# Turning the unit rows of a similarity kernel: PE transposes of float32 rows against one DMA transpose a tile of a two-part f16 row

## The chip, the cores and the metric

The kernel runs on one core of one Trainium2 chip. The metric is the device time of one execution in microseconds (us); lower is better. The profile's span is the time from the first to the last instruction of one profiled execution.

## The reference

The input x has 4 batches of 1024 rows (tokens) of 256 columns. Each row is normed to xn. Two branches of xn are added to x:

```
out      = gelu(xn);  out_norm = out / max(|out|, 1e-12)
sim      = out_norm @ out_norm.T                 (within a batch, earlier rows only)
gate     = 1 - alpha + alpha * exp(-tau * mix(max over earlier rows of sim, out_norm @ ema))
branch 1 = out * gate
x_mixed  = three-tap mix of xn along the rows
h        = x_mixed @ W1[p] + b1[p] for 9 paths;  scores = tanh(x_mixed @ Wo1 + bo1) @ Wo2 + bo2
branch 2 = layernorm(xn + (h @ W2[p] + b2[p] of the path with the highest score)) * gamma + beta
result   = x + branch 1 + branch 2
```

## The kernel before

The program is written per engine: each engine runs one fixed list of instructions in order, and semaphores tie the lists together. A batch is 8 tiles of 128 rows (`NT`), and the expert branch goes by groups of 4 tiles (`GT`), 8 groups in all (group G has the batch G // 2). Matmuls run in f16 as a high part and a low part of each operand (high x high, high x low, low x high), so every operand of a matmul has to be split.

The order of each engine's list comes from a table. `PLAN`, `FIRST` (first batch or group) and `LAST` (last one) give every step a start and a step width, in units of an eighth of a batch, counted from the batch's own start; `order` (L116) sorts all steps of an engine by that number, and `run` (L406) issues them. So a number moves a step within its engine's list, and never by time. `SETUP` steps stand once in the list.

The steps that the change touches are these. DVE is the vector engine, ACT the scalar engine, POOL the GpSimd engine, PE the matrix engine, and SP issues the DMAs.

- `unit` (L658, ACT) scales a tile of gelu rows `out_sb` by 1/norm (`rnorm`) into `unit_st`, one of 4 buffers of 128x256 float32.
- `unit_turn` (L1079, PE) turns the two 128x128 halves of `unit_st` into a bank of PSUM. The three banks `shortP` are used in turn by five kinds of short product (`SHORT`, L165), so each of them waits for the user three places earlier (`short_free`).
- `unit_hi` (L666, ACT) casts the bank to the f16 high part in `uT`, and `unit_lo` (L870, DVE) subtracts that from the bank and writes the f16 low part. `uT` has the columns of a batch along its free axis, twice buffered by batch.
- `ema_dot` and `sim` (L1087, L1099, PE) are the matmuls on `uT`; `sim_max` (L896, DVE) takes the row maxima.

The one-hot shares are the other path on SP. `argmax` (L927, DVE, six small steps) finds the path of each row, `pick` (PE) turns it into a bank, `keep_pick` (ACT) copies that to SBUF, `share` (L473, SP) stores it to DRAM, `fetch` (L481, SP) reads it back spread over partitions as masks, and `fetch_tail` (L491, SP) reads it for `tB`. `masked` (L952, DVE) waits for the masks at its first step (the instruction at L964), and everything of the expert branch follows: `high` on ACT, `low` on POOL, `expert` on PE, `residual` (L985) on DVE.

At the start, `tap_max` and `w_max` (L759, L789, DVE) take maxima of weights, and POOL reduces them over the partitions with PARTITION_ALL_REDUCE (L546, L550). The ordinary POOL operations around them are the powers `invert` (L536), `ema_norm` (L540, L542) and `invert_ss` (L569), and `mix_lo` (L575), the low part of the mixed rows, of which the first matmul of the router needs two. The DVE step `tap_max` waits for all seven small loads.

Of the kernel before, what the change touches and what calls it, by code (L numbers as in the profile page):

```python
# [28 lines left out]
P = 128  # L29
# [9 lines left out]

    row_stats=(-14.45, 0.2), variance=(-13.3, 0.35), invert=(-15.91, 0.7), shift=(-10.61, 0.6),  # L40
    norm=(-9.6, 0.4), transpose=(-8.15, 0.45), gelu=(-8.75, 0.4), square=(-8.75, 0.45), keep_x=(-7.85, 0.5),
    bound_ss=(-5, 0.31), invert_ss=(-5.69, 0.6), tap0=(-5.73, 0.75), tap1=(-5.55, 0.95), tap2=(-4.94, 0.8),
    mix_hi=(-3.6, 0.7), mix_lo=(-3.65, 0.5), unit=(-2.96, 0.2), unit_turn=(-2.9, 0.3), unit_hi=(-2.66, 0.35),
    unit_lo=(-2.75, 0.3),

    inv=(-0.89, 0), ema_dot=(3.4, 0), ema_sum=(4.55, 0), sim=(0.2, 0.65), sim_max=(0.75, 0.65),
    familiar=(8.54, 0), exponent=(7.5, 0), gate=(9, 0),

    router=(-2.55, 0), tanh=(-2.04, 0), keep_h8=(-0.87, 0), scores=(-2.05, 0), argmax=(-1.89, 0.005),
    pick=(-1.74, 0), keep_pick=(-1.4, 0), hidden=(-0.84, 0.75), masked=(-0.45, 0.7), high=(-0.11, 0.75),  # L50
    low=(-0.2, 0.6), low8=(1, 0), expert=(3.5, 0.7), residual=(3.5, 0.85), z_stats=(3.7, 1.05), z_var=(7.5, 0),
    z_invert=(7.3, 0), z_shift=(8.59, 0), affine=(8.7, 0.6), times_gamma=(8.75, 0.55), plus_beta=(9.45, 0.35),
    gated=(9.6, 0.05), final=(10.25, 0.2), share=(-3.91, 0), fetch=(-1.81, 0), fetch_tail=(-0.59, 0),
# [7 lines left out]

    row_stats=(-23.75, 0.1), variance=(-22.83, 0.05), invert=(-25.62, 0.1), shift=(-22, 0.6),
    norm=(-21.5, 0.55), transpose=(-19.36, 0.15), gelu=(-19.4, 0.7), square=(-17.15, 0.6), keep_x=(-19.1, 0.65),
    bound_ss=(-11.15, 0.45), invert_ss=(-11.21, 0.7), tap0=(-12.05, 0.7), tap1=(-8.9, 0.5), tap2=(-7.71, 0.9),
    mix_hi=(-7.6, 0.6), mix_lo=(-9.53, 0.45), unit=(-9.19, 0.35), unit_turn=(-16.35, 1.3),
    unit_hi=(-8.21, 0.25), unit_lo=(-7.25, 0.25),

    inv=(-2.29, 0), ema_dot=(0.07, 0), ema_sum=(-0.35, 0), sim=(-2.35, 0.55), sim_max=(-2.65, 0.6),
    familiar=(6.68, 0), exponent=(7.6, 0), gate=(8.75, 0),

    router=(-7.1, 0), tanh=(-5.94, 0), keep_h8=(-5.05, 0), scores=(-2.95, 0), argmax=(-4.85, 0.25),
    pick=(-1.71, 0), keep_pick=(-5.19, 0), hidden=(-0.49, 0.5), masked=(-0.35, 0.6), high=(0.54, 0.55),
    low=(-5.93, 1.3), expert=(3.15, 0.8), residual=(3.25, 1.05), z_stats=(3.51, 1.05), z_var=(7.2, 0),
    z_invert=(7.07, 0), z_shift=(8.13, 0), affine=(8.65, 0.45), times_gamma=(8.19, 0.4), plus_beta=(8.55, 0.8),
    gated=(9.41, 0.1), final=(11, 0.25), share=(-11.37, 0), fetch=(-5.51, 0), fetch_tail=(-1.8, 0),
# [4 lines left out]

    row_stats=(-15.45, 0.1), variance=(-13.2, 0.4), invert=(-13.16, 0.4), shift=(-10.61, 0.8), norm=(-8.8, 0.3),
    transpose=(-7.95, 0.4), gelu=(-7.9, 0.4), square=(-7.75, 0.45), keep_x=(-7.6, 0.45), bound_ss=(-3.89, 0.35),
    invert_ss=(-4.31, 0.6), tap0=(-5.4, 0.6), tap1=(-5.25, 0.65), tap2=(-4.81, 0.6), mix_hi=(-4.2, 0.65),
    mix_lo=(-5.15, 1.25), unit=(-2.84, 0.35), unit_turn=(-2.32, 0.4), unit_hi=(-1.99, 0.35),
    unit_lo=(-1.85, 0.4),

    inv=(-1.07, 0), ema_dot=(3.2, 0), ema_sum=(3.35, 0), sim=(0.4, 0.65), sim_max=(0.95, 0.6),
    familiar=(7.78, 0), exponent=(8.09, 0), gate=(8.6, 0),

    router=(-3.99, 0), tanh=(-4.06, 0), keep_h8=(-3.05, 0), scores=(-3.55, 0), argmax=(-2.65, 0.05),  # L90
    pick=(-2.01, 0), keep_pick=(-1.34, 0), hidden=(-1.4, 0.55), masked=(-0.81, 0.4), high=(-0.66, 0.35),
    low=(-1.3, 0.75), low8=(0.1, 0), expert=(8.04, 0.95), residual=(4, 0.95), z_stats=(4.19, 1.45),
    z_var=(8.8, 0), z_invert=(8.48, 0), z_shift=(12.96, 0), affine=(11.52, 1.3), times_gamma=(18.35, 1.1),
    plus_beta=(19.5, 2), gated=(14.21, 1.35), final=(26.25, 2.7), share=(-4.52, 0), fetch=(-4.28, 0),
# [1106 lines left out]
```

## Time and profile before

| | us |
|---|---|
| median of 3 runs | 279.18 (276.13 to 281.72) |
| span of the profiled execution | 277.5 |

The page and the trace give the span of the profiled execution and no further time of it; the median of the three runs stands 1.7 us above that span. In the rows below, a line of the grouped view gives the source line, engine, operation, output and input, shape and count; behind the bar the busy time and the mean of one; behind the second bar the idle time of the engine just before them, with what ended it. PEld is the weight load of PE.

### The profile page before, as it was taken

Reading aid. Unit: us, or ns where it says so; the run is one execution under the profiler, and the core shown is the slowest. Engines: PE = TensorE matmul, PEld = TensorE weight load, DVE = VectorE, ACT = ScalarE, POOL = GpSimd, SP = SyncE. Lnnn points to the kernel's source line nnn. Section 1 sums busy time; section 2 is a strip of 40 time slices with the busy share of each in tenths; the row PEclk is TensorE's granted clock in tenths of the full one; section 3 lists DMA queues with packets and bytes.
Section 4 is the critical chain, followed back from the end, with each engine's and each line's share of the span. In section 5 each row is a group of like instructions: output and inputs, shape, how many; then the busy total and the mean of one; then the engine's idle time right before and its main releaser. Section 6 shows DMA issues by size and latency. Waiting matters only on the chain. (4 is left out here: it accounts for less than half of the span.)

```text
span 277.5 us, 4372 instructions
## 1 busy us (share of the span) xinstructions
PE 199.6 (72%) x1360; PEld 126.9 (46%) x1360; DVE 224.3 (81%) x559; ACT 140.3 (51%) x335; POOL 162.9 (59%) x175
## 2 busy tenths in 40 slices
PE   0320005899699768997998699998969999797420
PEld 0210002555465446663765376665535766473310
DVE  4432836856999996999999999999996896879876
ACT  1374019377674763966486339665635541340220
POOL 3202023410947735274899647789967479579882
PEclk9999999999999997997999799999998999999985
DMA  5679200021013004000320060041005104201022
GB/s 152 134 140 355 75 0 1 0 67 35 1 38 65 0 7 95 1 2 13 106 60 0 23 155 1 1 121 57 2 0 128 50 1 102 75 0 55 24 77 76
DMA packets 20955, 15.92 MB, mean 57 GB/s; under 512 B 6322, under 2 KB 20932, under 8 KB 20932
## 3 DMA queue, kind: packets, MB, share of 16 engines
q1 hardware_dynamic: 20932, 15.64, 21.4%
q8 instruction: 11, 0.18, 0.3%
q14 instruction: 12, 0.10, 0.1%
HBM read 11.17 MB, written 4.46 MB: 56 GB/s over the span
## 5 line engine op out<-in xcount | busy, mean ns | idle before, releaser
L1108 PE MATMUL simP<-uT 128*128 128x512 f16 (+3 forms) x288 | 62.0, 352 | 2.7 <-DVE smax L901 2.7
L586 POOL TENSOR_TENSOR hl<-hm,hh 128x512 f16<-128x512 f32 x32 | 41.9, 1309 | 36.3 <-ACT hh L718 36.2
L1127 PE MATMUL hP<-xmT,w1h 128*128 128x512 f16 x160 | 42.0, 385 | 2.9 <-DVE hm L969 2.1
L1108 PEld LDWEIGHTS simP<-uT 128*128 128x128 f16 x288 | 27.3, 104 | 23.0 <-issue 8.6
L1167 PE MATMUL yP<-w2h,hh 128*128 128x256 f16 x128 | 35.5, 277 | 0.0
L1168 PE MATMUL yP<-w2h,hl 128*128 128x256 f16 x128 | 35.4, 277 | 0.0
L1169 PE MATMUL yP<-w2l,hh 128*128 128x256 f16 x128 | 35.3, 276 | 0.0
L1084 PE MATMUL shortP<-ident,unit_st 128*128 128x128 f32 x64 | 14.5, 334 | 26.4 <-ACT unit_st L663 24.7
L901 DVE TENSOR_REDUCE smax<-simP 128x1 f32<-128x512 f32 (+3 forms) x48 | 26.1, 544 | 4.6 <-PE simP L1108 4.6
L723 ACT ACTIVATE z<-z,zb,zr 128x256 f32<-128x256 f32 x32 | 18.2, 593 | 22.2 <-DVE zb L1005 22.1
L599 POOL TENSOR_TENSOR z<-z,gam 128x256 f32<-128x256 f32 x30 | 24.8, 831 | 7.8 <-ACT z L723 7.8
L575 POOL TENSOR_TENSOR xmT<-mixt,xmT 128x512 f16<-128x512 f32 x16 | 20.7, 1293 | 11.3 <-ACT xmT L689 11.3
L718 ACT CAST hh<-hm 128x512 f16<-128x512 f32 x32 | 19.6, 614 | 14.9 <-DVE hm L969 14.5
L606 POOL TENSOR_TENSOR z<-z,bet 128x256 f32<-128x256 f32 x30 | 25.0, 836 | 0.5
L663 ACT ACTIVATE unit_st<-out_sb,rnorm 128x256 f32<-128x256 f32 x32 | 15.8, 507 | 17.9 <-POOL rnorm L569 17.8
L969 DVE SCALAR_TENSOR_TENSOR hm<-hP,b1n,mask_sb 128x512 f32<-128x512 f32 x32 | 23.6, 737 | 0.9 <-PE hP L1127 0.9
L1127 PE MATMUL hP<-xmT,w1l 128*128 128x512 f16 x80 | 24.3, 385 | 0.0
L1076 PE MATMUL shortP<-ident,xn_st 128*128 128x128 f32 x64 | 13.7, 321 | 14.6 <-DVE xn_st L861 14.6
L1021 DVE SCALAR_TENSOR_TENSOR out_sb<-out_sb,gate,x_sb 128x256 f32<-128x256 f32 x32 | 24.1, 795 | 0.0
L1127 PEld LDWEIGHTS hP<-xmT,w1h 128*128 128x128 f16 x160 | 15.3, 99 | 17.8 <-DVE hm L969 3.0
L1084 PEld LDWEIGHTS shortP<-ident,unit_st 128*128 128x128 f32 x64 | 8.5, 165 | 31.3 <-ACT unit_st L663 28.1
L640 ACT ACTIVATE out_sb<-xn_st 128x256 f32<-128x256 f32 x32 | 13.2, 413 | 11.9 <-DVE xn_st L861 11.9
(145 smaller groups left out, 446.5 us busy)
## 6 DMA issues: line engine op xcount, KB each, us to landing
mask_sb<-onehots SPq DMA_DIRECT2D x16, 256.0 KB, 3.9
out<-out_sb SPq DMA_DIRECT2D x14, 256.0 KB, 2.8
x_sb<-in_L_attn_x SPq DMA_DIRECT2D x3, 1024.0 KB, 10.4
x_sb<-in_L_attn_x SPq DMA_DIRECT2D x4, 256.0 KB, 3.4
w1s<-in_L_ffn_W SPq DMA_DIRECT2D x2, 288.0 KB, 4.7
w2s<-in_L_ffn_W SPq DMA_DIRECT2D x1, 512.0 KB
...
```

Source lines behind the costliest of these rows:

```text
L586: nc.gpsimd.tensor_tensor(hl[:, g, q - 1], hm[:, m % 4], hh[:, g, q - 1], ALU.subtract).then_inc(lo_done, 1)
L599: nc.gpsimd.tensor_tensor(z[:, g, i], z[:, g, i], gam[:, :], ALU.mult).then_inc(w_gamma, 1)
L606: nc.gpsimd.tensor_tensor(z[:, g, i], z[:, g, i], bet[:, :], ALU.add).then_inc(w_affine, 1)
L901: nc.vector.reduce_max(smax[:, t, lo // 4:lo // 4 + 1], simP[q % 2][:, 0:(hi - lo) * P], AX.X).then_inc(sim_free, 1)
L969: stt(hm[:, m % 4], hP[H % 2][:, :], b1n[:, q - 1:q], mask_sb[:, g, q - 1], ALU.add, ALU.mult).then_inc(hm_done, 1)
L1021: stt(out_sb[:, b, t], out_sb[:, b, t], gate[:, b, t:t + 1], x_sb[:, b, t], ALU.mult, ALU.add).then_inc(gated, 1)
L1084: last = nc.tensor.transpose(rows[:, k], unit_st[:, t % 4, k * P:(k + 1) * P], ident[:, :])
L1108: last = mm(bank[:, 0:w], u[:, i * KD + k, t * P:(t + 1) * P], u[:, j * KD + k, lo * P:hi * P], start=(n == 0), stop=(n == len(terms) - 1))
L1127: last = mm(hP[H % 2][:, :], (w1h, w1l)[i][:, k, cols], xmT[:, b % 2, j * KD + k, g * GW:(g + 1) * GW], start=(n == 0), stop=(n == len(ter ...
L1167: mm(yP[:, :], hh[:, g, j, cols], w2h[:, j], start=False, stop=False)
L1168: mm(yP[:, :], hl[:, g, j, cols], w2h[:, j], start=False, stop=False)
L1169: last = mm(yP[:, :], hh[:, g, j, cols], w2l[:, j], start=False, stop=(j == NJ - 1))
```

## The change

The rows are split before they are turned. `unit_st` becomes 4 buffers of 128x512 f16. `unit` on ACT writes the high part into its first half, and `unit_lo` on DVE, now a scalar_tensor_tensor on three SBUF operands, writes out * rnorm - high into its second half. `unit_turn` moves to SP as one DMA transpose of 128x512 f16 a tile, into the four blocks of `uT`. `unit_hi` is gone, and so is the use of `shortP` by `unit_turn`. A buffer of `unit_st` is free when its DMA has landed, told by one semaphore for each of the 4 buffers; `sim` and `ema_dot` wait for these.

```diff
-            unit_st = sb("unit_st", [P, 4, D])
+            unit_st = sb("unit_st", [P, 4, 2 * D], F16)
...
-    SHORT = in_order(("transpose", "unit_turn", "scores", "ema_dot", "pick"))
+    SHORT = in_order(("transpose", "scores", "ema_dot", "pick"))
...
+            def unit_turn(n, t):
+                sp.wait_ge(ul_ready, NT * n + t + 1)
+                if t == 0:
+                    need(sp, sim_ready, NP * (n - 1))
+                    need(sp, ema_ready, n - 1)
+                sp.dma_start_transpose(uT[:, n % 2, :, t * P:(t + 1) * P],
+                                       unit_st[:, t % 4]).then_inc(tu_done[t % 4], 16)
...
-                need(act, tu_done, X - 3)
-                nc.scalar.activation(unit_st[:, t % 4], out_sb[:, n, t], ACT.Copy,
+                need(act, tu_done[t % 4], 16 * (X // 4))
+                nc.scalar.activation(unit_st[:, t % 4, 0:D], out_sb[:, n, t], ACT.Copy,
                                      scale=rnorm[:, n % 2, t:t + 1]).then_inc(unit_ready, 1)
-
-            def unit_hi(n, t):
...
-                dve.wait_ge(uh_ready, NT * n + t + 1)
-                u = uT[:, n % 2, :, t * P:(t + 1) * P]
-                tt(u[:, KD:2 * KD], rows_in(short("unit_turn", n, t)), u[:, 0:KD], ALU.subtract).then_inc(ue_done, 1)
+                dve.wait_ge(unit_ready, NT * n + t + 1)
+                stt(unit_st[:, t % 4, D:2 * D], out_sb[:, n, t], rnorm[:, n % 2, t:t + 1], unit_st[:, t % 4, 0:D],
+                    ALU.mult, ALU.subtract).then_inc(ul_ready, 1)
...
-                pe.wait_ge(ue_done, NT * b + t + 1)
+                for lane in range(4):
+                    need(pe, tu_done[lane], 16 * (NT // 4 * b + (t - lane + 4) // 4))
```

Nearly all numbers of the three tables change as well, so every list of instructions is reordered. Two lines of `PLAN` show the kind:

```diff
-    share=(-3.91, 0), fetch=(-1.81, 0), fetch_tail=(-0.59, 0), tap_max=(-22.75, 0), w_max=(-11.3, 0)
+    share=(-1.29, 0), fetch=(-1.1, 0), fetch_tail=(-0.38, 0), tap_max=(-23.43, 0), w_max=(-8.41, 0)
```

DVE's list at the very start, before (L834 and L842 are the row statistics, L847 the variance that POOL waits for, L762 and L764 `tap_max`, L853 and L861 the norm):

```order
L834 BN_STATS stats<-x_sb 128x6 x8
L842 BN_AGGR mv<-stats 128x2 x4
L847 TENSOR_SCALAR var_e<-mv 128x4
L842 BN_AGGR mv<-stats 128x2 x4
L847 TENSOR_SCALAR var_e<-mv 128x4
L762 TENSOR_REDUCE kabs<-kmix 128x2
L764 TENSOR_REDUCE amax<-kabs 128x1
```

The same stretch of DVE's list now:

```order
L822 BN_STATS stats<-x_sb 128x6 x8
L750 TENSOR_REDUCE kabs<-kmix 128x2
L752 TENSOR_REDUCE amax<-kabs 128x1
L830 BN_AGGR mv<-stats 128x2 x4
L835 TENSOR_SCALAR var_e<-mv 128x4
L830 BN_AGGR mv<-stats 128x2 x4
L835 TENSOR_SCALAR var_e<-mv 128x4
```

`tap_max`, with its wait for the small loads, now stands ahead of the variance.

POOL's list at the start, before (from the first reduction over partitions to the low parts of the mixed rows; an ISA row is the loading of code that goes with a change between the two kinds of operation):

```order
L546 ISA
L546 ISA gmax<-amax 128x1
L540 ISA
L540 TENSOR_TENSOR knobs_e<-e_base,knobs 128x3
L542 TENSOR_TENSOR ema_n<-ema_n,mhalf 128x1
L550 ISA
L550 ISA gmax<-amax 128x5
L569 ISA
L569 TENSOR_TENSOR rnorm<-ss_b,mhalf 128x4 x2
L575 TENSOR_TENSOR xmT<-mixt,xmT 128x512 x4
```

The same stretch of POOL's list now:

```order
L542 ISA
L542 ISA gmax<-amax 128x1
L536 ISA
L536 TENSOR_TENSOR knobs_e<-e_base,knobs 128x3
L538 TENSOR_TENSOR ema_n<-ema_n,mhalf 128x1
L565 TENSOR_TENSOR rnorm<-ss_b,mhalf 128x4 x2
L546 ISA
L546 ISA gmax<-amax 128x5
L571 ISA
L571 TENSOR_TENSOR xmT<-mixt,xmT 128x512 x2
```

The powers `rnorm` moved ahead of the second reduction; the number of code loads is the same.

SP's list where the first batch ends and the second begins, before (the share, fetches and tails of two groups):

```order
L479 DMA onehots<-ohT 32x512
L487 DMA mask_sb<-onehots 64x4x512 x2
L489 DMA mask<-onehots 64x512
L496 DMA tB<-onehots 32x512 x2
L479 DMA onehots<-ohT 32x512
L487 DMA mask_sb<-onehots 64x4x512 x2
L489 DMA mask<-onehots 64x512
L496 DMA tB<-onehots 32x512 x2
```

The same place of SP's list now:

```order
L467 DMA onehots<-ohT 32x512
L475 DMA mask_sb<-onehots 64x4x512 x2
L477 DMA mask<-onehots 64x512
L484 DMA tB<-onehots 32x512 x2
L491 DMA_TRANSPOSE uT<-unit_st 128x4x128 x6
L467 DMA onehots<-ohT 32x512
L475 DMA mask_sb<-onehots 64x4x512 x2
L477 DMA mask<-onehots 64x512
L491 DMA_TRANSPOSE uT<-unit_st 128x4x128 x2
L484 DMA tB<-onehots 32x512 x2
```

Six of a batch's eight transposes now stand ahead of the share of the batch's first group, two behind its fetch.

## Rows read from the trace of the kernel before

**Rows 1.** The page, busy time, share of the span and instructions of PE and DVE.

```profile
PE 199.6 (72%) x1360; PEld 126.9 (46%) x1360; DVE 224.3 (81%) x559; ACT 140.3 (51%) x335; POOL 162.9 (59%) x175
```

**Rows 2.** Busy time by stretch, from 60 us on, with the granted clock.

```profile
60.00:278.00 218.00, 180.73 (x1287) 115.71 (x1285) 192.54 (x442) 115.38 (x271) 147.83 (x139) 0.95 0.17 46
```

**Rows 3.** What DVE waited for from 60 us on: us in total, times, longest.

```profile
DVE hm L964 <- DMA mask<-onehots: 6.3, 5, 2.4
DVE z L985 <- PE yP L1169: 4.1, 5, 2.3
DVE smax L901 <- PE simP L1108: 2.3, 2, 1.4
DVE ems L894 <- PE shortP L1095: 2.3, 1, 2.3
```

**Rows 4.** Grouped view by shape, the three operations that turn and split a tile.

```profile
L1084 PE MATMUL shortP<-ident,unit_st 128*128 128x128 f32 x64 | 14.5, 334 | 26.4 <-ACT unit_st L663 24.7 <-DVE uT L873 1.5 <-ACT ohT L707 0.2
...
L873 DVE TENSOR_TENSOR uT<-shortP,uT 128x256 f16<-128x256 f32 x32 | 13.2, 413 | 5.8 <-ACT uT L671 5.8
...
L671 ACT CAST uT<-shortP 128x256 f16<-128x256 f32 x32 | 11.6, 367 | 10.8 <-PE shortP L1084 10.7
```

**Rows 5.** One line's durations (ns, min/median/max): DVE operations with a PSUM or two SBUF inputs.

```profile
L873 DVE TENSOR_TENSOR uT<-shortP,uT x32: 399/412/425, 42.3 to 220.7; 128x256 f16<-128x256 f32 x32
...
L985 DVE SCALAR_TENSOR_TENSOR z<-x_sb,inv,yP x32: 455/468/482, 83.4 to 265.5; 128x256 f32<-128x256 f32 x32
...
L1021 DVE SCALAR_TENSOR_TENSOR out_sb<-out_sb,gate,x_sb x32: 468/675/1406, 120.5 to 270.2; 128x256 f32<-128x256 f32 x32
...
L884 DVE SCALAR_TENSOR_TENSOR mixt<-xnT,kmix_s,mixt x16: 729/743/1560, 35.8 to 195.5; 128x512 f32<-128x512 f32 x16
```

**Rows 6.** Grouped view of DVE from 60 us on, operations with two SBUF inputs.

```profile
L1021 DVE SCALAR_TENSOR_TENSOR out_sb<-out_sb,gate,x_sb 128x256 f32<-128x256 f32 x32 | 24.1, 795 | 0.0
...
L884 DVE SCALAR_TENSOR_TENSOR mixt<-xnT,kmix_s,mixt 128x512 f32<-128x512 f32 x12 | 12.8, 1068 | 0.0
...
L878 DVE SCALAR_TENSOR_TENSOR mixt<-xnT,kmix_s,mixt 128x512 f32<-128x512 f32 x12 | 10.8, 903 | 0.0
```

**Rows 7.** Timeline of POOL in the first 50 us: start, duration, and idle time before.

```profile
7.68 2.03 POOL L536 TENSOR_TENSOR rstd<-var_e,mhalf 128x4 f32<-128x4 f32 x2 [3.97 <-DVE var_e L847]
15.67 0.38 POOL L546 PARTITION_ALL_REDUCE gmax<-amax  x1 [5.96 <-issue]
24.66 0.90 POOL L540 TENSOR_TENSOR knobs_e<-e_base,knobs 128x3 f32<-128x3 f32 x1 [8.61 <-issue]
...
32.33 0.39 POOL L550 PARTITION_ALL_REDUCE gmax<-amax  x1 [6.24 <-issue]
39.56 2.05 POOL L569 TENSOR_TENSOR rnorm<-ss_b,mhalf 128x4 f32<-128x4 f32 x2 [6.84 <-issue]
...
47.53 1.16 POOL L575 TENSOR_TENSOR xmT<-mixt,xmT 128x512 f16<-128x512 f32 x1 [2.13 <-ACT xmT L689]
```

**Rows 8.** Timeline of DVE: the first variance, and the wait for the small loads.

```profile
7.03 0.36 DVE L842 BATCH_NORM_AGGREGATE mv<-stats 128x2 f32<-128x6 f32 x4
...
10.20 0.16 DVE L762 TENSOR_REDUCE kabs<-kmix 128x2 f32<-128x6 f32 x1 [2.12 <-DMA ema_col<-in_L_attn_ema_out]
```

**Rows 9.** Timeline of PE: the first matmuls of the router.

```profile
48.91 1.91 PE L1127 MATMUL hP<-xmT,w1h 128*128 128x512 f16 x4
```

**Rows 10.** DMA issues: count, KB each, median us from issue to landing.

```profile
x_sb<-in_L_attn_x SPq DMA_DIRECT2D x3, 1024.0 KB, 10.4
x_sb<-in_L_attn_x SPq DMA_DIRECT2D x4, 256.0 KB, 3.4
...
out<-out_sb SPq DMA_DIRECT2D x4, 128.0 KB, 1.8
```

**Rows 11.** Timeline of DVE: the first and the last of the second batch's eight low parts.

```profile
93.92 0.42 DVE L873 TENSOR_TENSOR uT<-shortP,uT 128x256 f16<-128x256 f32 x1
...
107.93 0.42 DVE L873 TENSOR_TENSOR uT<-shortP,uT 128x256 f16<-128x256 f32 x1
```

More of the change, by code:

```diff
@@ L38 @@
 PLAN = dict(
[L40 to L53, printed above, removed]
@@ new lines @@
+    mix_hi=(-3.61, 0.7), mix_lo=(-3.63, 1.06), unit=(-3.22, 0.24), unit_turn=(-2.81, 0.3), unit_lo=(-3.3, 0.27),
+    inv=(-0.35, 0), ema_dot=(4.22, 0), ema_sum=(7.12, 0), sim=(0.2, 0.65), sim_max=(0.75, 0.65),
+    familiar=(8.6, 0), exponent=(8.73, 0), gate=(9, 0), router=(-2.55, 0), tanh=(-2.04, 0), keep_h8=(-0.87, 0),
+    scores=(-2.35, 0), argmax=(-1.89, 0.005), pick=(-1.74, 0), keep_pick=(-1.27, 0), hidden=(-1, 0.75),
+    masked=(-0.45, 0.7), high=(-0.11, 0.75), low=(-0.2, 0.6), low8=(0.76, 0), expert=(3.5, 0.7),
@@ L60 @@
     PLAN,
[L62 to L75, printed above, removed]
+    row_stats=(-26.65, 0.09), variance=(-22.21, 0), invert=(-27.41, 0), shift=(-22, 0.01), norm=(-21.2, 1.07),
@@ new lines @@
+    transpose=(-19.36, 0.15), gelu=(-20.8, 1.02), square=(-14.93, 0.6), keep_x=(-19.58, 0.65),
+    bound_ss=(-11.15, 0.45), invert_ss=(-11.62, 0.7), tap0=(-12.05, 0.7), tap1=(-9.53, 0.79), tap2=(-7.71, 0.91),
+    mix_hi=(-7.6, 0.6), mix_lo=(-8.07, 0.45), unit=(-9.62, 0.35), unit_turn=(-9.5, 0.3), unit_lo=(-8.67, 0.37),
+    inv=(-0.99, 0), ema_dot=(0.07, 0), ema_sum=(-0.15, 0), sim=(-2.35, 0.55), sim_max=(-2.65, 0.6),
+    familiar=(4.5, 0), exponent=(7.26, 0), gate=(9.27, 0), router=(-5.87, 0), tanh=(-6.82, 0), keep_h8=(-3.26, 0),
@@ new lines @@
+    scores=(-3.57, 0), argmax=(-4.19, 0.25), pick=(-1.78, 0), keep_pick=(-5.19, 0), hidden=(-0.49, 0.5),
+    masked=(-0.35, 0.6), high=(0.54, 0.55), low=(-5.49, 1.3), low8=(1.98, 0), expert=(3.68, 0.8),
+    residual=(3.25, 1.05), z_stats=(3.51, 1.19), z_var=(7.5, 0), z_invert=(7.61, 0), z_shift=(8.08, 0),
+    affine=(8.65, 0.45), times_gamma=(7.72, 0.4), plus_beta=(8.55, 0.7), gated=(10.34, 0.1), final=(11, 0.26),
+    share=(-1.33, 0), fetch=(-0.84, 0), fetch_tail=(-1, 0), ema_norm=(-14.94, 0), tap_max=(-22.75, 0),
@@ L79 @@
     PLAN,
[L81 to L94, printed above, removed]
@@ L95 @@
-    fetch_tail=(-3.9, 0),
+    row_stats=(-17.95, 0.12), variance=(-14.39, 0.44), invert=(-13.16, 0.4), shift=(-9.79, 0.8), norm=(-8.8, 0.3),
+    transpose=(-7.86, 0.4), gelu=(-8.1, 0.4), square=(-7.75, 0.45), keep_x=(-7.6, 0.45), bound_ss=(-5.26, 0.61),
+    invert_ss=(-4.31, 0.6), tap0=(-5.61, 0.6), tap1=(-5.44, 0.67), tap2=(-4.81, 0.6), mix_hi=(-4.52, 0.65),
+    mix_lo=(-5.39, 1.25), unit=(-3.05, 0.35), unit_turn=(-2.32, 0.4), unit_lo=(-2.29, 0.4), inv=(-10.16, 0),
+    ema_dot=(3.48, 0), ema_sum=(3.35, 0), sim=(0.4, 0.65), sim_max=(0.95, 0.6), familiar=(7.91, 0),
@@ new lines @@
+    exponent=(7.85, 0), gate=(8.91, 0), router=(-3.99, 0), tanh=(-4.38, 0), keep_h8=(-3.69, 0), scores=(-3.62, 0),
+    argmax=(-2.65, 0.13), pick=(-1.67, 0), keep_pick=(-1.15, 0), hidden=(-1.4, 0.55), masked=(-0.81, 0.39),
+    high=(-0.04, 0.36), low=(-1.3, 0.75), low8=(0.1, 0), expert=(9.55, 0.95), residual=(3.99, 0.95),
+    z_stats=(4.07, 1.45), z_var=(8.8, 0), z_invert=(9.29, 0), z_shift=(15.77, 0), affine=(11.52, 1.3),
+    times_gamma=(18.52, 1.1), plus_beta=(25.7, 2), gated=(14.28, 1.35), final=(26.25, 2.82), share=(-1.27, 0),
@@ L1077, in transpose @@
                 last.then_inc(tx_done, 1)
-            def unit_turn(n, t):
-                pe.wait_ge(unit_ready, NT * n + t + 1)
-                short_free("unit_turn", n, t)
-                rows = rows_in(short("unit_turn", n, t))
-                for k in range(KD):
-                    last = nc.tensor.transpose(rows[:, k], unit_st[:, t % 4, k * P:(k + 1) * P], ident[:, :])
-                last.then_inc(tu_done, 1)
             def ema_dot(b):
                 u = uT[:, b % 2]
-                pe.wait_ge(ue_done, NT * b + NT)
+                for lane in range(4):
+                    pe.wait_ge(tu_done[lane], 16 * NT // 4 * (b + 1))
                 pe.wait_ge(ema_split, 1)
```

40 lines of the change are left out of this document (21 added, 19 removed).

## The prediction

> **What bounds the kernel now.** I read the page's busy times first, then the busy time by stretch, then what DVE waited for, and only then single lines. The page has DVE at 81% of the span, PE at 72%, and the others lower [rows 1]. The average hides two stages. In the first 60 us the kernel starts up, and DVE is busy for 224.3 - 192.5 = 31.8 us of it. From 60 us on DVE is busy for 192.5 of 218 us, that is 88% [rows 1, 2]. PE has 180.7 us there, but it is in nobody's way for most of it: all that DVE waited for from PE in that stage is 4.1 + 2.3 + 2.3 = 8.7 us, and for the masks 6.3 us [rows 2, 3]. So from 60 us on the kernel is as long as DVE's list plus some 15 us of named waits and the rest in small gaps. What PE or ACT is spared counts only through those waits; what DVE is given counts nearly in full.
>
> **The start.** Here the long chain is POOL's, which changes three times and back between ordinary operations and reductions over partitions; each change shows as 6 to 8.6 us in which POOL waits for nothing that the profile shows [rows 7]. The number of changes stays, but two things move.
> First, the variance now stands behind the DVE step that waited for the small loads until 10.20; before, the variance was begun at 7.03 and POOL started at 7.68, 0.65 later [rows 7, 8]. Now it begins near 10.5, and POOL's two powers start near 11.2 and end at 13.2 (2.03).
> Second, `rnorm` comes ahead of the second reduction. So the chain reads, with the idle times of the rows: 13.2 + 5.96 + 0.38 = 19.6 (first reduction), + 8.61 = 28.2, + 1.4 for the two small powers (24.66 to 32.33 less the 6.24 of the next change) = 29.6, + 2.05 = 31.7 (rnorm), + 6.24 + 0.39 = 38.3 (second reduction), + 6.84 = 45.1, and two low parts of 1.16 each = 47.4 [rows 7]. Before, the second low part ended at 47.53 + 1.16 = 48.7 and the router started at 48.91, 0.2 later [rows 7, 9]. It now starts near 47.6: -1.3 us. What hides the eight new transposes here is this chain: rnorm is there at 31.7, 16 us ahead of the router. If their landing is slow, that cover is thin, because ACT issues six `unit` steps in a row, the fifth of which waits for the first DMA, and the high parts of the weights stand behind them; I keep 5 us above nothing as the far end (-3 to +5).
>
> **DVE's low part.** The step was a subtraction from PSUM of 0.413 us, 32 times, and it hardly varies, 399 to 425 ns [rows 4, 5]. Now it reads `out_sb` and `unit_st`, both in SBUF. Its form undisturbed is that of L985, a scalar_tensor_tensor of the same 256 columns that reads PSUM for one input: 0.468 us, 455 to 482 ns, and of L1021's shortest, 468 ns [rows 5]. But L1021, with two SBUF inputs, takes 795 ns in the mean and up to 1406 [rows 5, 6]. The taps, in the same stretches of the list as the low parts, stand between: L884 has 1068 ns from 60 us on against a median of 743, L878 903 against the same 743 (it has the same size), so 0.325 and 0.16 us above, 0.24 in the mean [rows 5, 6]. I take 0.47 + 0.24 = 0.71 us, which is 0.30 more than now. Of the 32, 24 lie in the stage that DVE bounds: 24 x 0.30 = +7.2 us. The ends are 24 x 0.055 = +1.3 (never disturbed) and 24 x 0.38 = +9.2 (as dear as L1021). The eight of the first batch fall into DVE's idle time and cost nothing.
> The Trainium skill says why (SBUF - State Buffer, "SBUF: two separate sides"): DVE and GpSimd share a pair of ports under an exclusive lock, which a DVE operation with two SBUF inputs needs against a GpSimd operation that reads SBUF, and the loser waits for the whole instruction. By that rule the old low part, with one SBUF input, never met the lock and the new one does; the spread of L1021 beside the flat L873 agrees [rows 5].
>
> **PE and ACT are spared.** 64 matmuls of 334 ns that overlap to 14.5 us go from PE, 48 of them from 60 us on, about 10.9 us; ACT loses 32 casts of 367 ns, 11.6 us [rows 4]. `unit_turn` also leaves the ring of three PSUM banks, so `transpose`, `scores` and `pick` no longer wait for its low parts. Neither engine bounds the stage, so all this can give back is DVE's waits: of the 8.7 us for PE and of the 6.3 for masks [rows 3]. The ends are 0 and -15.0. About 3 us of the PE waits (ems and one smax) belong to the first matmuls after the start, which a few transposes less don't shorten much. I take -5.0, mostly the expert's.
>
> **SP's queue and the masks.** 32 transposes are added and no share is dropped. In each of the last three batches six transposes stand ahead of the share. Their release is `unit_lo` on DVE, and all six low parts stand ahead of the six argmax steps, so SP has issued them when the picked row arrives; behind SP's wait nothing else is queued that is due. The cost is at most one issue in progress. I take 0. One end is -6.3, counted above already. The other is a round trip that grows at each of those three shares by what a landing of 256 KB (3.4) has over one of 128 KB (1.8), 3 x 1.6 = +5 [rows 10]; the trace has no transpose to say it better.
>
> **The buffer ring.** `unit` of tile t + 4 waits until the DMA of tile t has landed. Each round is 0.5 (unit), 0.7 (low part), 0.5 (issue) and the landing, L. In the second batch the eight low parts of before were spread over 107.93 - 93.92 = 14.0 us, 2.0 us a tile, so four tiles give 8.0 us [rows 11]. The ring is free while L stays under 8.0 - 1.7 = 6.3 us. For L, 128 KB lands after 1.8, 256 KB after 3.4 and 1 MB after 10.4 [rows 10]. By its size I take 3.5, and no stall: 0. At 10.4 it is 4.1 us a batch.
>
> **The sum.** 277.5 - 1.3 + 7.2 - 5.0 = 278.4 us of span. The median of the runs stood 1.7 above the span, so the forecast is 280.1 us. A measurement of this kernel can tell about 2% (5.6 us) from no change, so this is no change.
>
> **The rivals.**
> A, faster: freed PE and ACT take nearly all of DVE's waits away, the masks' too. For it: the 15.0 us are real and the tables are new throughout. Against it: the mask wait follows DVE's own argmax and a round trip through DRAM that the change leaves alone. Price: -15.0 + 3.0 of the start's waits that stay, +1.3 for undisturbed low parts, -1.3: 277.5 - 12.0 = 265.5, with 1.7 267.2 us.
> B, slower: the transposes land late and the ring of four buffers stalls ACT, and DVE at its next low part. It decides from L = 6.3 us. At L = 10.4, 4.1 us in each of four batches, 16.4: 280.1 + 16.4 = 296.5 us. For it: a transpose is four blocks and no row shows one; against it: every plain load of that size lands in under 4 us. In the Trainium skill (VectorE: DVE Perf Modes, "The three transpose paths") a 128x128 two-byte transpose takes 1309 ns by DMA, and 390 ns on TensorE. By that figure four blocks are an estimated 5.2 us, just inside the ring, and with a landing time on top just outside; no run here shows it yet.
> C, slower: the low parts are as dear as L1021 and the waits stay, since DVE's list is only longer: 277.5 - 1.3 + 9.2 = 285.4, with 1.7 287.1 us. It decides if the low part's mean is above 0.75 us. For it: POOL is busy 147.8 of these 218 us [rows 2].
>
> **How the numbers follow.** Forecast 46%, A 22%, B 17%, C 15%. A is all faster by over 2%, and the forecast's low side adds 3 points: 0.25. B and nearly all of C (12 points) are slower, with 2 points of the forecast's high side: 0.31, and 0.44 stays within 2%. The forecast's own range is 274 to 286. The range goes from 268, most of A, to 293, most of B.
>
> **What would show it.** Right: a low part of 0.65 to 0.77 us in the mean on DVE and some 7 us more of it; transposes that land in under 6 us and no wait of ACT's `unit` for a DMA; the router's first matmul near 47.6; PE's share of DVE's waits near half; mask waits as before. Wrong: DVE waiting for `unit`, mask waits of many us (SP), a router that starts after 50, or a DVE busy time that hardly grew.

## The result, and the profile after

The changed kernel takes 286.7 us in the median of its runs (284.4 to 287.7), the kernel before 278.1 us in the runs beside it: ratio 1.033, 95% interval 1.025 to 1.041. The change makes the kernel slower. The forecast was 280.1 us and no change. The time lies inside the stated range (268 to 293) but just outside the forecast's own (274 to 286), and a slower kernel had a chance of 0.31; the time of rival C (287.1 us) is what came out, though not by its mechanism, as shown below. The profiled execution has a span of 285.8 us, 8.3 more than before. Some executions of a kernel come out over 1.5% above its fastest; the ratios leave these slow ones out, and the profiled executions of new_path_old_order and low_one_column below are two of them.

The page's first part (busy us, share of the span, instructions), for the kernel after:

```profile
PE 191.6 (67%) x1296; PEld 119.5 (42%) x1296; DVE 223.9 (78%) x559; ACT 130.8 (46%) x303; POOL 157.9 (55%) x175
```

PE lost 8.0 us and ACT 9.5 against [rows 1], as the change intends. DVE is busy as long as before, 223.9 against 224.3 us, in a span that is 8.3 us longer. So the loss is idle time of DVE: 53.2 us before, 61.9 now. The same stretch as [rows 2], up to this kernel's end (columns: stretch, its length, then PE, PEld, DVE, ACT, POOL busy, granted clock, DMA share, GB/s), and what DVE waited for in it, against [rows 3]:

```profile
60.00:285.80 225.80, 178.21 (x1238) 111.07 (x1236) 191.01 (x443) 108.54 (x249) 141.85 (x139) 0.93 0.25 58
```

```profile
DVE hm L952 <- DMA mask<-onehots: 13.4, 5, 4.9
DVE z L973 <- PE yP L1149: 7.8, 8, 2.0
DVE unit_st L860 <- ACT unit_st L659: 2.0, 2, 1.4
DVE smax L889 <- PE simP L1088: 1.8, 4, 0.7
DVE hm L957 <- PE hP L1107: 1.5, 4, 0.4
```

The wait for the masks has doubled, 6.3 to 13.4 us, and the wait for the expert's rows nearly, 4.1 to 7.8. These two are 10.8 us more, and the `ems` wait of 2.3 is gone. PE has less to do and is waited for longer. That is the riddle the experiments had to solve. PE's granted clock fell as well, from 0.95 to 0.93 of full speed from 60 us on: the products of router and hidden blocks (L1107, L1127 before) take 403 ns in the mean for 379, which is part of why PE lost only 8.0 us and not the 14.5 of the transposes.

DVE's lines from 60 us on (busy, mean ns, idle before), against [rows 4, 6], and the spread of the low part over the whole span:

```profile
L1009 DVE SCALAR_TENSOR_TENSOR out_sb<-out_sb,gate,x_sb 128x256 f32<-128x256 f32 x32 | 20.1, 640 | 0.0
L860 DVE SCALAR_TENSOR_TENSOR unit_st<-out_sb,rnorm,unit_st 128x256 f16<-128x256 f32 x24 | 17.2, 715 | 2.0 <-ACT unit_st L659 2.0
...
L872 DVE SCALAR_TENSOR_TENSOR mixt<-xnT,kmix_s,mixt 128x512 f32<-128x512 f32 x12 | 9.2, 767 | 0.1
L866 DVE SCALAR_TENSOR_TENSOR mixt<-xnT,kmix_s,mixt 128x512 f32<-128x512 f32 x12 | 8.9, 739 | 0.0
```

```profile
L860 DVE SCALAR_TENSOR_TENSOR unit_st<-out_sb,rnorm,unit_st x32: 458/476/1460, 33.1 to 227.1; 128x256 f16<-128x256 f32 x32
```

The low part costs 715 ns in the 24 places that count, 0.30 us more than the 413 of before. But three other kinds of operation became cheaper: the gated rows L1009 640 ns for 795, the taps L872 767 for 1068 and L866 739 for 903. Together they give back 4.0 + 3.6 + 1.9 = 9.5 us, more than the low part's 7.2 (24 x 0.302).

Of these 24 low parts 15 take 0.46 to 0.49 us and nine take 0.74 to 1.46. Each of the nine runs beside an instruction of POOL. One pair from the timelines (start, duration), DVE's first and then POOL's:

```profile
206.31 1.46 DVE L860 SCALAR_TENSOR_TENSOR unit_st<-out_sb,rnorm,unit_st 128x256 f16<-128x256 f32 x1
```

```profile
206.33 1.16 POOL L582 TENSOR_TENSOR hl<-hm,hh 128x512 f16<-128x512 f32 x1
```

The starts are 0.02 us apart and don't show which of the two held the other up; that DVE's took 1 us more than undisturbed is what the rows give.

### The profile page after: what moved, and what is told of

It is laid out like the page before. It is cut to its first block and busy times, and to the rows that moved or that the text cites. A ratio compares the mean times of both kernels' runs of the same rounds, so it can differ in the third digit from the quotient of the medians.

```text
span 285.8 us, 4267 instructions
## 1 busy us (share of the span) xinstructions
PE 191.6 (67%) x1296; PEld 119.5 (42%) x1296; DVE 223.9 (78%) x559; ACT 130.8 (46%) x303; POOL 157.9 (55%) x175
## 5 line engine op out<-in xcount | busy, mean ns | idle before, releaser
L1107 PE MATMUL hP<-xmT,w1h 128*128 128x512 f16 x160 | 45.1, 408 | 42.6 <-POOL xmT L571 37.9
L582 POOL TENSOR_TENSOR hl<-hm,hh 128x512 f16<-128x512 f32 x32 | 37.9, 1185 | 57.7 <-ACT hh L706 57.7
L1088 PE MATMUL simP<-uT 128*128 128x512 f16 (+3 forms) x288 | 56.7, 331 | 5.3 <-DVE smax L889 5.3
L1107 PEld LDWEIGHTS hP<-xmT,w1h 128*128 128x128 f16 x160 | 15.1, 101 | 57.9 <-issue 42.7
L1088 PEld LDWEIGHTS simP<-uT 128*128 128x128 f16 x288 | 25.9, 100 | 24.7 <-issue 8.1
L571 POOL TENSOR_TENSOR xmT<-mixt,xmT 128x512 f16<-128x512 f32 x16 | 21.2, 1329 | 10.9 <-issue 7.0
L1107 PE MATMUL hP<-xmT,w1l 128*128 128x512 f16 x80 | 26.1, 411 | 0.0
L1062 PE MATMUL shortP<-ident,xn_st 128*128 128x128 f32 x64 | 13.7, 316 | 18.4 <-DVE xn_st L849 18.4
L659 ACT ACTIVATE unit_st<-out_sb,rnorm 128x256 f16<-128x256 f32 x32 | 15.1, 501 | 19.0 <-DMA uT<-unit_st 12.4
L860 DVE SCALAR_TENSOR_TENSOR unit_st<-out_sb,rnorm,unit_st 128x256 f16<-128x256 f32 x32 | 20.9, 655 | 2.0 <-ACT unit_st L659 2.0
L973 DVE SCALAR_TENSOR_TENSOR z<-x_sb,inv,yP 128x256 f32<-128x256 f32 x32 | 15.1, 471 | 8.0 <-PE yP L1149 7.8
L703 ACT CAST tB<-hm 64x512 f16<-64x512 f32 x8 | 4.9, 618 | 34.5 <-DVE hm L952 34.5
L1009 DVE SCALAR_TENSOR_TENSOR out_sb<-out_sb,gate,x_sb 128x256 f32<-128x256 f32 x32 | 20.1, 640 | 0.0
```

The costliest lines, as they stand in the source:

```text
L571: nc.gpsimd.tensor_tensor(xmT[:, n % 2, KD + k, cols], mixt[:, c], xmT[:, n % 2, k, cols], ALU.subtract).then_inc(xl_done, 1)
L582: nc.gpsimd.tensor_tensor(hl[:, g, q - 1], hm[:, m % 4], hh[:, g, q - 1], ALU.subtract).then_inc(lo_done, 1)
L1009: stt(out_sb[:, b, t], out_sb[:, b, t], gate[:, b, t:t + 1], x_sb[:, b, t], ALU.mult, ALU.add).then_inc(gated, 1)
L1088: last = mm(bank[:, 0:w], u[:, i * KD + k, t * P:(t + 1) * P], u[:, j * KD + k, lo * P:hi * P], start=(n == 0), stop=(n == len(terms) - 1))
L1107: last = mm(hP[H % 2][:, :], (w1h, w1l)[i][:, k, cols], xmT[:, b % 2, j * KD + k, g * GW:(g + 1) * GW], start=(n == 0), stop=(n == len(ter ...
```

## The experiments

Each is compared with the kernel before, run on the same chip. Ratios are time over the kernel before with 95% intervals; the kernel after stands at 1.033 [1.025, 1.041]. Gains against the kernel after are differences of medians; the experiments ran on three chips, and the kernel before had medians of 277.4 to 278.5 us beside them, so by these figures such a gain can be off by an estimated 1 us. Tables written in fewer lines shift the line numbers of some of these kernels by two.

**new_path_old_order.** The tables of before, put under the new code; only the unit steps and SP's share and fetches keep their new numbers.

```diff
-    ... every number of the kernel after
+    ... the numbers of the kernel before, but
     unit=(-3.22, 0.24), unit_turn=(-2.81, 0.3), unit_lo=(-3.3, 0.27), share=(-1.29, 0), fetch=(-1.1, 0),
```

> The changed kernel with the number tables of the kernel before for every step but the unit steps and the three steps of SP (share, fetch, fetch_tail), which keep the new numbers; nothing is left out of the computation. Theory O (the loss is made by the retuned lists, which leave less work between argmax and the masks and delay the groups): the span falls from 285.8 to 276 to 280 us, near the kernel before, and DVE's wait for the masks from 60 us on falls from 13.4 to near 6 us. Theory R (ring of four buffers) and theory D (price of the low part on DVE): the span stays within 3 us of 285.8, with ACT's waits of unit for the transposes at 8 us or more (R) and a low part of 0.65 us (both).

316.0 us, ratio 1.139 [1.130, 1.148]; nobody expected that. On SP's timeline the stores of a result stand ahead of the share, which leaves 5.7 us after its one-hots were cast at 170.21:

```profile
174.10 0.40 SPq L457 DMA_DIRECT2D out<-out_sb  x1
174.54 1.23 SPq L489 DMA_TRANSPOSE uT<-unit_st  x1
175.88 0.51 SPq L465 DMA_DIRECT2D onehots<-ohT  x1
176.49 0.38 SPq L457 DMA_DIRECT2D out<-out_sb  x1
```

I had moved the share behind the old place of `final` (group three back: 4G - 12 + 10.25 = 4G - 1.75, the share at 4G - 1.29). The mixture was unfair, and its 30.8 us of mask waits (from 60 us on, in a span of 318.3) show how dear a late share is.

**old_order_outs_behind.** The same, with `final` at the new numbers as well.

```diff
-    final=(10.25, 0.2),
+    final=(11.16, 0.15),
```

> As new_path_old_order, but the step final (on SP the stores of the result) keeps the new numbers too, since the stores of the group three back stood ahead of the share there and held it back by 5 to 6 us from the fifth group on; nothing is left out. Theory O (the retuned lists as a whole lose time against the old ones): the shares leave within 0.1 us of the cast, and the span is 276 to 282. Theory N (the old lists don't suit the new path: router, unit and low parts stand too close together there): the span stays above 290 with mask waits above 15 us.

296.9 us, ratio 1.066 [1.059, 1.073], 10 us slower than the kernel after. So the theory that the retuned lists make the loss falls in this form: the new path costs some 18 us on this mixture of the old lists with new numbers for unit steps and SP, and 10 less on the retuned ones. Its rival foresaw the span above 290 us (292.8) but mask waits above 15 us, and they are 12.4. Its page:

```profile
PE 191.9 (66%) x1296; PEld 119.2 (41%) x1296; DVE 230.8 (79%) x559; ACT 131.5 (45%) x303; POOL 162.8 (56%) x175
```

DVE is busy for 230.8 us, 6.5 more than before: with the old lists nothing pays for the dearer low part. Its router starts at 52.74, 3.8 us later than in [rows 9], and one unit step in the start holds DVE for 9.6 us.

**before_lo_from_sbuf.** The low part of the kernel before, made to read two SBUF buffers; it leaves out the right values of the low part, not the work.

```diff
-                tt(u[:, KD:2 * KD], rows_in(short("unit_turn", n, t)), u[:, 0:KD], ALU.subtract).then_inc(ue_done, 1)
+                stt(u[:, KD:2 * KD], out_sb[:, n, t].rearrange(halves, k=KD), rnorm[:, n % 2, t:t + 1],
+                    x_sb[:, n, t].rearrange(halves, k=KD), ALU.mult, ALU.subtract).then_inc(ue_done, 1)
```

> The kernel before, with all its lists, PE transposes and waits, but its low part reads two SBUF buffers (out_sb and x_sb, as a scalar_tensor_tensor) in place of the PSUM bank; the low parts' values are not those of the reference (that part of the computation is changed). Theory D: the low part's mean rises from 0.41 to 0.65 us or more, the span by 24 x 0.24 = 6 us, to 283 or more. Theory that collisions are only handed about between DVE and POOL: the low part's mean rises as far, but the other two-input instructions (the gated rows, the taps) get cheaper by as much, DVE's busy time stays within 2 us of 224, and the span within 3 us of 277.5.

283.7 us, ratio 1.024 [1.019, 1.029]: 6.3 us, for this alone. The page and the line:

```profile
PE 201.1 (71%) x1360; PEld 126.8 (45%) x1360; DVE 231.0 (82%) x559; ACT 140.2 (50%) x335; POOL 161.9 (57%) x175
...
L874 DVE SCALAR_TENSOR_TENSOR uT<-out_sb,rnorm,x_sb 128x256 f16<-128x256 f32 x32 | 21.2, 661 | 5.7 <-ACT uT L671 5.6
```

Theory D holds: 661 ns in place of 413 and DVE's busy time up by 6.7 us; only the span, up by 4.6 us to 282.1, stays under the 283 that it asked for. The handing about of collisions is small where the lists stay (L1023, the gated rows, 754 ns for 795).

**low_one_column.** The kernel after, with most of the low part taken out.

```diff
-                stt(unit_st[:, t % 4, D:2 * D], out_sb[:, n, t], rnorm[:, n % 2, t:t + 1], unit_st[:, t % 4, 0:D],
-                    ALU.mult, ALU.subtract).then_inc(ul_ready, 1)
+                W = D if NT * n + t < 4 else 1
+                stt(unit_st[:, t % 4, D:D + W], out_sb[:, n, t, 0:W], rnorm[:, n % 2, t:t + 1],
+                    unit_st[:, t % 4, 0:W], ALU.mult, ALU.subtract).then_inc(ul_ready, 1)
```

> The changed kernel, but after the first four tiles the low part is computed for one column of 256 only; the rest of the low parts keeps old values (this part of the computation is left out). DVE's list from 60 us on gets shorter by about 24 x (0.65 - 0.06) = 14 us. Theory D (DVE's list is what the span is made of): the span falls by 11 to 14 us, to 272 to 275. Theory O or R (what counts are waits for round trips of the masks and of the buffers): at least half of the 14 us comes back as waits of DVE for masks, unit or PE, and the span falls by 7 us or less, to 279 or more.

281.2 us, ratio 1.013 [1.007, 1.020]: 5.5 us less, under the 7 of theory O or R. DVE's busy time fell by only 7.6 us, to 216.3. (Its wait for the expert's rows rose from 7.8 to 11.9, but in an execution with a lower granted clock, 0.924 for 0.942, so that isn't put down to the edit.) Its low parts (the row below: ns, min/median/max) still take up to 1197 ns, 28 of them with a single column: much of what they took was never their own work.

```profile
L861 DVE SCALAR_TENSOR_TENSOR unit_st<-out_sb,rnorm,unit_st x32: 198/214/1197, 32.4 to 225.2; 128x1 f16<-128x1 f32 x28, 128x256 f16<-128x256 f32 x4
```

Even without the low part the new kernel is above the old one, so the low part is not the only loss.

**ring8.** Eight buffers for the split rows.

```diff
-        unit_st = sb("unit_st", [P, 4, 2 * D], F16)
+        unit_st = sb("unit_st", [P, 8, 2 * D], F16)
...
-                need(act, tu_done[t % 4], 16 * (X // 4))
+                need(act, tu_done[t % 8], 16 * (X // 8))
```

> The changed kernel with eight buffers and eight semaphores for the split rows in place of four, so that no unit step waits for a transpose of its own batch; nothing is left out. Theory R: ACT's 12.4 us of waits for the transposes go, and with them at least 3 us of span, to 283 us or less. Theory O or D: the waits go and reappear as waits of ACT for something else, and the span stays within 1.5 us of 285.8.

284.3 us, ratio 1.022 [1.014, 1.030]. In the kernel after ACT waited (us, times, longest):

```profile
ACT unit_st L659 <- DMA uT<-unit_st: 12.4, 7, 3.0
```

All of that is gone; the median fell by 2.4 us and the span by as much. The intervals overlap, so by itself this is likely, not shown; the theory had asked for 3 us of span. DVE's mask waits are 10.8 us for 13.4.

**mix_lo_back.** In the trace after, PE twice stands before the router of a middle batch (start, duration, idle before):

```profile
97.75 1.87 PE L1107 MATMUL hP<-xmT,w1h 128*128 128x512 f16 x4 [5.72 <-POOL xmT L571]
...
153.62 1.64 PE L1107 MATMUL hP<-xmT,w1h 128*128 128x512 f16 x4 [4.60 <-POOL xmT L571]
```

It waits for the low part of the mixed taps on POOL, whose second to fourth chunk the table moved back.

```diff
-    mix_lo=(-3.63, 1.06),
+    mix_lo=(-3.65, 0.5),
```

> The changed kernel with one pair of numbers put back: the low part of the tap mix on POOL has the step 0.5 of before in place of 1.06 in the two middle batches, so that its second to fourth chunk stand earlier on POOL; nothing is left out. Theory O1 (the late low part of the mix holds up the router and the hidden blocks of both middle batches, where PE waited 5.7 us at 97.75 and 4.6 us at 153.62): both waits go, the router's group (argmax of the third and fifth group) ends 3 us or more earlier in each, and the span falls by 4 to 8 us, to 278 to 282. Rival (the waits of PE are slack, DVE and the masks set the pace): the two waits go, the span moves by less than 1.5 us.

283.3 us, ratio 1.014 [1.008, 1.021], 3.4 us less than after in the median and 4.2 in the span (281.6), which is inside the expected 4 to 8. Both waits are gone. Argmax ends at 103.7 for 104.6 in the third group and at 159.4 for 162.0 in the fifth, less than the 3 us expected: in the third group PE now starts the router at 95.23, 2.5 us sooner, after a wait of 3.2 us for `hm` of DVE, and DVE is busy for 9.8 of the 10 us from 95 on. Theory O1 had the mechanism, and its step in the middle was too large.

One thing did not come back here, the granted clock. The stretch from 95 to 105 us in the kernels before, after and mix_lo_back (columns as above, the clock third from the end):

```profile
95.00:105.00 10.00, 6.37 (x44) 4.30 (x44) 9.71 (x22) 7.12 (x17) 4.63 (x4) 0.97 0.02 5
```

```profile
95.00:105.00 10.00, 6.39 (x19) 3.24 (x20) 7.52 (x19) 4.36 (x9) 3.78 (x3) 0.54 0.33 66
```

```profile
95.00:105.00 10.00, 8.91 (x31) 4.78 (x32) 9.83 (x23) 5.26 (x10) 5.18 (x4) 0.52 0.33 66
```

After its idle time PE works here at the lower of its two levels, 1.2 GHz in place of 2.4. The products of scores, which stand ahead of argmax, show the price (before, then after):

```profile
97.75 1.05 PE L1143 MATMUL shortP<-wo2s,sT 64*128 64x9 f32 x8
```

```profile
101.33 1.87 PE L1123 MATMUL shortP<-wo2s,sT 64*128 64x9 f32 x8 [0.86 <-ACT sT L683]
```

With the router's products (2.7 us for 1.5) that is 2.1 us ahead of the third group's argmax which no wait of a row names. Whether the idle time is what brings the clock down, and what the clock costs in the whole of the 8.6 us, was not tried.

**first_expert_back.** In the kernel before, PE turned the one-hots of the third group as soon as argmax had ended: by the timelines argmax ended at 101.86 and their cast at 102.92. In the kernel after, the last row of the first group's expert stands between them, and the cast ends 3.9 us after argmax; ACT's row:

```profile
107.94 0.57 ACT L695 CAST ohT<-shortP 32x512 f16<-32x512 f32 x1 [4.31 <-PE shortP L1131]
```

```diff
-    expert=(3.68, 0.8),
+    expert=(3.15, 0.8),
```

> The changed kernel with one pair of numbers put back: the expert of the first group is placed at 3.15 + 0.8 a row in place of 3.68 + 0.8, so that on PE its last row no longer stands between the scores and the turned one-hots (pick) of the third group; nothing is left out. Theory O2 (this row delays the share of the third group: 3.9 us from the end of argmax to the end of the cast, where before it was 1.1): the cast ends 1.1 us after argmax, the masks come 2 to 3 us earlier, and the span falls by 1.5 to 3 us, to 283 to 284.5. Rival (the group is held up later by the router's late mix anyway): the share comes 2 to 3 us earlier and the span stays within 1 us of 285.8.

284.7 us, ratio 1.021 [1.015, 1.026]; the cast now ends 1.1 us after argmax, and the masks come 1.9 us sooner. The gain is 2.0 us in the median and 3.0 in the span, both in the expected band, with intervals that just overlap.

**both_back_ring8.** The last three edits at once.

> The changed kernel with both pairs of numbers put back (the low part of the mix in the middle batches, the expert of the first group) and eight buffers for the split rows in place of four; nothing is left out. If the three losses lie behind one another, their gains add up: 2.4 (ring, measured) + 4 to 8 + 1.5 to 3, a span of 273 to 278, equal to the kernel before or below it. If they cover one another, the span is that of the best of the three alone, 279 to 282.

281.9 us, ratio 1.011 [1.006, 1.016]: 4.8 us below the kernel after, clearly, where the three gains would add up to 7.8. They partly cover one another, as expected for a span of 279 to 282; it is 279.8.

**turns_behind_fetch.** SP's timeline of the kernel after at the seventh group, whose one-hots were cast at 214.59:

```profile
207.80 7.91 SPq L491 DMA_TRANSPOSE uT<-unit_st  x3
215.82 0.51 SPq L467 DMA_DIRECT2D onehots<-ohT  x1
216.68 1.19 SPq L491 DMA_TRANSPOSE uT<-unit_st  x1
217.97 1.62 SPq L475 DMA_DIRECT2D mask_sb<-onehots  x2
```

A third transpose, with its wait for its low part, stands ahead of the share and a fourth ahead of the fetch.

```diff
 LAST
-    unit_turn=(-2.32, 0.4),
+    unit_turn=(-1.0, 0.35),
```

> As both_back_ring8, and the eight transposes of the last batch stand on SP behind the fetch of the masks of the seventh group, not around its share; nothing is left out. Theory S (a transpose on SP that waits for its low part holds up the share and the fetch queued behind it: 210.39 of the cast to 211.99 of the share in mix_lo_back, 2.2 us in both_back_ring8, and 4.6 us from the share to the end of the fetch where 3.4 is usual): the masks of the seventh group arrive 3 us earlier, DVE's wait of 2.8 us for them goes, and the span falls by 1 to 3 us, to 277 to 279. Rival (the late transposes hold up the last batch's similarities by as much): the mask wait goes and the span stays within 1 us of 279.8 or rises.

279.6 us, ratio 1.005 [1.001, 1.009]. The share follows the cast at once, and DVE's wait there is gone:

```profile
210.43 0.30 SPq L465 DMA_DIRECT2D onehots<-ohT  x1
211.92 1.25 SPq L473 DMA_DIRECT2D mask_sb<-onehots  x2
213.22 0.61 SPq L475 DMA_DIRECT2D mask<-onehots  x1
213.93 1.22 SPq L489 DMA_TRANSPOSE uT<-unit_st  x1
```

The wait went as theory S has it; the gain (2.3 us in the median, 1.7 in the span) is likely, not shown, as the two intervals overlap. The other groups' mask waits stay (12.4 us in all from 60 us on). With these four edits 7.1 of the 8.6 us are back, and nothing of the computation is changed. The end of argmax by group, read from DVE's timelines, shows where:

| end of argmax, us | 1st group | 3rd | 5th | 7th | span |
|---|---|---|---|---|---|
| before | 55.8 | 101.9 | 154.9 | 206.4 | 277.5 |
| after | 57.1 | 104.6 | 162.0 | 213.1 | 285.8 |
| turns_behind_fetch | 57.3 | 104.4 | 160.2 | 209.3 | 278.1 |
| old_order_outs_behind | 60.2 | 108.8 | 165.5 | 218.2 | 292.8 |

**turns_behind_low_one.** The same with the low part cut to one column, now after the first eight tiles.

> As turns_behind_fetch, but after the first eight tiles the low part is computed for one column of 256 only; the rest of the low parts keeps old values (this part of the computation is left out). It takes some 24 x 0.43 = 10 us from DVE. Theory D (with the waits made by the new lists gone, DVE's list sets the span again): the time falls 6 us or more below turns_behind_fetch. Theory W (the waits for masks and experts take what DVE is given): it falls by 4 us or less.

276.6 us, ratio 0.993 [0.989, 0.997]: 3.0 us below turns_behind_fetch, for 5.0 us less DVE (218.5 for 223.5). Theory W holds. Even with its low part nearly free, this path in this order gains only 0.7% on the kernel before.

**old_outs_ring8.** old_order_outs_behind with the ring of eight.

> As old_order_outs_behind, with eight buffers and semaphores for the split rows in place of four; nothing is left out. There ACT waited 12.3 us for the transposes and DVE up to 9.6 us for a unit step in the start. If the ring of four is what makes the old lists lose 18 us on the new path, the span falls from 292.8 by 6 to 12 us; if it is the low part's price (DVE is busy for 230.8 us there against 224.3 before) and the position of the low parts, it falls by 3 us or less.

296.2 us, ratio 1.064 [1.055, 1.072], 0.7 us less than with four. The ring isn't what the old lists lose by.

**before_idle_turns.** What do the transposes cost by themselves?

```diff
+            def idle_turn(n, t):
+                sp.wait_ge(ue_done, NT * n + t + 1)
+                ...
+                sp.dma_start_transpose(idle_out[:, X % 3], idle_in[:, :]).then_inc(idle_done[X % 3], 16)
```

> The kernel before, all of it, with 32 DMA transposes of the same size (128x512 f16 to 128x4x128) added on SP's queue from a buffer of zeros into scratch that nothing reads, each behind the low part of its tile and behind the fetches of its group; nothing is left out. Theory M (the transposes themselves cost by their packets and by the access to SBUF, whoever waits for them): DVE, ACT or POOL instructions get longer, landings of masks rise above 3.9 us, and the span rises by 2 us or more. Theory N (only what waits for a transpose, or is queued behind one, pays): the span stays within 1 us of 277.5 and the longest stall is that of an output store.

288.5 us, ratio 1.041 [1.030, 1.053], from transposes that nobody waits for. But they did not stand behind all fetches, as the expectation says: at the fourth, sixth and eighth group two or three of them stand between a share and its fetch, and there the fetch ends 1.6, 1.6 and 3.7 us later after its share than before. At the fourth group:

```profile
129.49 0.32 SPq L471 DMA_DIRECT2D onehots<-ohT  x1
129.93 2.52 SPq L495 DMA_TRANSPOSE idle_out<-idle_in  x2
132.54 1.26 SPq L479 DMA_DIRECT2D mask_sb<-onehots  x2
```

```profile
DVE hm L964 <- DMA mask<-onehots: 14.2, 7, 5.1
```

DVE's mask waits rose by 7.9 us, 5.9 of them at these three groups, while its busy time rose by 1.0 and the median landing of the mask fetches stayed at 3.9 us (3.8 here). Theory M had asked for later landings and longer instructions, theory N for a span within 1 us; the span rose by 6.7 us, and most of that is queue, not traffic. That this is all of it isn't shown: a kernel with the eight transposes clear of every share was not run, and the median rose by more (10.6) than the profiled span.

## Why the prediction was right or wrong, step by step

That the time fell inside 268 to 293 us is owed to the width that rivals B and C gave the range. The forecast's own sum missed by 6.6 us, and of its signs of being right only two came: the low part's mean and the landing of the transposes.

**The start (-1.3): wrong, +1.0.** POOL's chain after, against [rows 7]:

```profile
11.86 2.02 POOL L532 TENSOR_TENSOR rstd<-var_e,mhalf 128x4 f32<-128x4 f32 x2 [8.16 <-DVE var_e L835]
19.81 0.38 POOL L542 PARTITION_ALL_REDUCE gmax<-amax  x1 [5.92 <-issue]
29.82 0.89 POOL L536 TENSOR_TENSOR knobs_e<-e_base,knobs 128x3 f32<-128x3 f32 x1 [9.63 <-issue]
...
31.22 1.99 POOL L565 TENSOR_TENSOR rnorm<-ss_b,mhalf 128x4 f32<-128x4 f32 x2
39.10 0.83 POOL L546 PARTITION_ALL_REDUCE gmax<-amax  x1 [5.89 <-issue]
46.91 2.84 POOL L571 TENSOR_TENSOR xmT<-mixt,xmT 128x512 f16<-128x512 f32 x2 [6.98 <-issue]
```

```profile
49.89 1.86 PE L1107 MATMUL hP<-xmT,w1h 128*128 128x512 f16 x4 [27.57 <-POOL xmT L571]
```

The order of the links is the one forecast. Their sizes were not: the powers start at 11.86, not 11.2; the second change of POOL took 9.63 us, not the 8.61 of the row before; two low parts took 2.84, not 2.32. Those three are +2.2, the miss is 2.3. The first came with the small loads, which ended DVE's wait at 10.94 and not at the 10.20 of [rows 8]:

```profile
10.94 0.16 DVE L750 TENSOR_REDUCE kabs<-kmix 128x2 f32<-128x6 f32 x1 [3.23 <-DMA ema_col<-in_L_attn_ema_out]
```

The second goes with the new order of the start: that change of POOL takes 9.0 to 9.9 us in all eight kernels that have it, and 7.2 to 8.7 in the six with the old one. Why is open. (The prediction's "three times and back" are four changes, two to a reduction and two from one; its sum has all four.)

**The low part (+7.2): its own size right, its place in the sum not.** 715 ns stands beside the 710 forecast, and 24 x 0.302 = 7.2 us. before_lo_from_sbuf gives 6.3 us of time for the same step on the old lists. The Trainium skill (SBUF - State Buffer, "SBUF: two separate sides") describes a port pair that a DVE operation with two SBUF inputs and a GpSimd operation that reads SBUF take in turn, each for its whole instruction; the trace agrees, with 0.46 to 0.49 us when undisturbed and up to 1.46 in the nine cases beside a POOL instruction. The term failed as "DVE's list grows by 7.2": I had kept all other durations. The order of the lists seems to decide who meets whom, which is argued from the totals. DVE is busy for 230.8 us with the old lists and 223.9 with the new, on the same code.

**PE and ACT are spared (-5.0): the step that failed most.** The waits did not shrink. The four of [rows 3] were 15.0 us; the same four are 13.4 + 7.8 + 1.8 + 0 = 23.0 now, and 2.0 us of waiting for `unit` are new. I priced the work that PE and ACT are spared. What DVE waits for is the latest link of a chain, and new numbers moved three such links back: `mix_lo` on POOL (3.4 us by its experiment), the first group's expert on PE (2.0), and the share of the seventh group (about 2). These three, with the ring, are what gave back 7.1 us. I also kept the pace of PE's products, and they ran at a lower clock for longer. (The 48 transposes taken away from 60 us on were 9.6 us, not 10.9; no term used that.)

**SP's queue (0, at most +5): wrong, about +2.** I argued that six transposes stand ahead of the share, and their low parts ahead of argmax, in each of the last three batches. That holds for the two middle ones; the list shown in The change is such a place. In the last batch only three transposes stand ahead of the share, and the third one's low part not ahead of argmax (argmax ended at 213.05, the third low part began at 214.02): SP issued three transposes over 207.80 to 215.71 and held the share back. Moving all eight was worth 1.7 us of span and 2.3 of the median.

**The buffer ring (0): wrong, likely +2.4.** I asked for the landing time and got it right to the safe side (2.5 us in the median against 3.5 assumed). The transposes, issue on SP, who waited, and landing:

```profile
L491 SPq DMA_TRANSPOSE uT<-unit_st x32: 1188/1210/2152, 33.6 to 227.6; - x32
...
  ACT unit_st L659: 12.4, 7
...
DMA to landing us min/median/max: 2.4/2.5/4.7
```

The ring stalled all the same, 5.4 us in the start and 7.0 in the last batch; the two middle batches, from one of which the bound was worked out, have no stall. The bound of 6.3 us took 2.0 us a tile from one batch, and took 0.5 us from the low part to the issue. In the last batch the issue itself waits: behind 1.2 us for each transpose, behind DVE's list, and behind the share. Rival B had the ring right in kind and its price far too high; its landing of 10.4 is excluded by this row, where the longest is 4.7. The estimate of 5.2 us from the Trainium skill's single block (VectorE: DVE Perf Modes, "The three transpose paths") is excluded too: four blocks landed in 2.5 us together in the median.

**The rivals.** A (waits vanish) is refuted by the waits above. C hit the time, but it asked for a low part above 0.75 us and a longer DVE list; the low part is 0.715 and DVE's busy time did not grow. Had the lists stayed, C's mechanism would have been the nearest, with before_lo_from_sbuf as its measure.

**What stays open.** On the old lists the new path costs 18.4 us. The low part's 6 and the start's 3.8 are known; the ring gives 0.7; the rest (mask waits on SP's queue, by before_idle_turns the likeliest) is argued, not shown. How much of the 8.6 us is PE's lower clock is open too. The old path under the new lists, which would show what the lists are worth there, was not tried, since the engines would wait for each other in a circle.
